# Softmax division moved from the probabilities to the attention outputs, with the row sums carried by DMA

**Trace summary.** How to read it: one execution, slowest core, us unless ns; L and a number is a source line. 1 busy time by engine, 2 the same in 40 slices (tenths; PEclk the granted TensorE clock), 3 DMA queues, 4 the chain that set the end, 5 groups by cost and what they waited for, 6 DMA issues and landing times. The chain is left out here.

```text
span 1655.2 us, 39171 instructions
## 1 busy us (share of the span) xinstructions
PE 1454.5 (88%) x11874; PEld 1026.9 (62%) x11874; DVE 1313.7 (79%) x2650; ACT 1300.1 (79%) x3991; POOL 853.7 (52%) x807
## 2 busy tenths in 40 slices
PE   1667899999899989999899989999899999997865
PEld 1335566767576766667576766767576666665544
DVE  2476998988889888998889888898889898887451
ACT  1374889898888979888788978888798989888281
POOL 2616466564636556464637566474646656452501
PEclk9859999999999999999999999999999999998878
DMA  6283776766666666766666676766666677665251
GB/s 210 89 188 93 159 150 138 156 142 148 137 151 139 143 140 136 156 148 143 139 144 148 145 135 142 148 146 144 136 133 154 139 152 149 139 154 104 77 89 26
DMA packets 597157, 228.03 MB, mean 138 GB/s; under 512 B 545600, under 2 KB 562896, under 8 KB 596432
## 3 DMA queue, kind: packets, MB, share of 16 engines
q1 hardware_dynamic: 587792, 220.29, 60.8%
q10 hardware_dynamic: 9152, 5.13, 1.1%
HBM read 19.82 MB, written 4.19 MB: 15 GB/s over the span
## 5 line engine op out<-in xcount | busy, mean ns | idle before, releaser
L914 ACT ACTIVATE ps_scores<-ps_scores,neg_max 128x256 f32<-128x256 f32 x1024 | 459.4, 454 | 64.7 <-DVE neg_max L801 63.3
L927 ACT ACTIVATE probs<-ps_scores,row_inv 128x256 f16<-128x256 f32 x1024 | 400.6, 479 | 115.6 <-DVE row_inv L807 103.2
L815 DVE SCALAR_TENSOR_TENSOR probs<-ps_scores,row_inv,probs 128x256 f16<-128x256 f32 x1024 | 423.4, 477 | 30.7 <-ACT probs L927 26.5
L1210 PE MATMUL ps_scores<-k_T,q_T 64*128 64x256 f32 x2048 | 302.4, 412 | 110.3 <-DVE probs L815 98.2
L801 DVE TENSOR_REDUCE neg_max<-ps_scores 128x4 f32<-128x1024 f32 x256 | 311.3, 1216 | 10.3 <-PE ps_scores L1210 9.9
L1210 PEld LDWEIGHTS ps_scores<-k_T,q_T 64*128 64x128 f32 x2048 | 185.5, 191 | 174.8 <-DVE probs L815 84.3
L628 POOL TENSOR_TENSOR rstd<-var_eps,minus_half 128x2 f32<-128x2 f32 x64 | 45.6, 712 | 402.7 <-DVE var_eps L740 383.2
L1230 PE MATMUL ps_o<-turned_space,v 128*64 128x256 f16 x3072 | 229.6, 288 | 9.4 <-DVE o_parts L795 5.9
L643 POOL TENSOR_TENSOR q_T<-x_cos,swap 128x512 f32<-128x512 f32 x128 | 162.1, 1267 | 139.5 <-DMA swap<-x_sin 127.0
L914 ACT ACTIVATION_READ_ACCUMULATOR ps_scores<-ps_scores,neg_max 128x1 f32 x1024 | 218.8, 214 | 0.0
L1230 PEld LDWEIGHTS ps_o<-turned_space,v 128*64 128x64 f16 x3072 | 155.2, 114 | 101.0 <-issue 85.9
(11 more groups left out here) (123 smaller groups left out, 3263.3 us busy)
## 6 DMA issues: line engine op xcount, KB each, us to landing
swap<-x_sin SPq DMA_DIRECT2D x512, 128.0 KB, 2.5
x_in<-in_x SPq DMA_DIRECT2D x16, 256.0 KB, 2.7
turned_space<-probs SPq DMA_TRANSPOSE x256, 4.4
out<-x_res ACTq DMA_DIRECT2D x16, 256.0 KB, 2.5
c_in<-in_ctx SPq DMA_DIRECT2D x16, 192.0 KB, 2.4
v<-in_L_xcond_sa_wq SPq DMA_DIRECT2D x1, 1024.0 KB, 9.8
h_T<-in_L_xcond_sa_wkv SPq DMA_DIRECT2D x1, 1024.0 KB, 11.1
turned_space<-in_L_xcond_sa_wkv SPq DMA_DIRECT2D x1, 1024.0 KB, 13.1
```

The costliest lines, as they stand in the source:

```text
L815: last = nc.vector.scalar_tensor_tensor(out=probs_16[j][:, 1, a * N:(a + 1) * N], in0=ps_scores[j][:, a * N:(a + 1) * N], scalar=row_inv[: ...
L914: last = nc.scalar.activation(block, block, ACT.Exp, bias=neg_max[:, j, a:a + 1], accum_out=row_sum[:, j, a:a + 1])
L927: last = nc.scalar.activation(probs_16[j][:, 0, a * N:(a + 1) * N], ps_scores[j][:, a * N:(a + 1) * N], ACT.Copy, scale=row_inv[:, j, a:a ...
L1210: last = nc.tensor.matmul(ps_scores[g % 2][:, at:at + N], q[rows, s, tt * P:(tt + 1) * P], k[rows, s, :], start=True, stop=True)
```

**Old kernel.**

| | before |
|---|---|
| time, median of 3 runs | 1656.67 us (1652.37 to 1658.17) |
| time of the profiled execution, and its span | 1657.69 us, 1655.2 us |
| TensorE busy | 1454.5 us (88%) |
| VectorE busy | 1313.7 us (79%) |
| ScalarE busy | 1300.1 us (79%) |
| GpSimd busy | 853.7 us (52%) |
| SyncE's DMA queue, share of the 16 DMA engines' span | 60.8% |
| from 600 to 1200 us: TensorE busy, granted clock, DMA share | 560.22 us, 0.99, 0.66 |
| GpSimd, 128x512: conversion to float16, subtraction | 609 ns, 1156 ns |

**Reference program.**

```python
def _attn(xq, ctx, wq, wkv, wo, bo):
    q = _heads(xq @ wq)
    k, v = jnp.split(ctx @ wkv, 2, axis=-1)
    ...
    q = _rope(q, sq, cq)
    k = _rope(k, sk, ck)
    sim = jnp.einsum('bhnd,bhmd->bhnm', q, k) * DH ** (-0.5)
    a = jax.nn.softmax(sim, axis=-1)
    o = jnp.einsum('bhnm,bhmd->bhnd', a, v)
    o = o.transpose(0, 2, 1, 3).reshape(xq.shape[0], xq.shape[1], MID)
    return o @ wo + bo
...
x = _attn(attn_in, attn_in, sa_wq, sa_wkv, sa_wo, sa_bo) + x
...
x = _attn(cross_in, ctx_n, ca_wq, ca_wkv, ca_wo, ca_bo) + x
...
h = jax.nn.gelu(ffn_in @ ff_w1 + ff_b1, approximate=False)
x = h @ ff_w2 + ff_b2 + x
```

**Patch.** Exponentials are no longer divided by their row sums. The scaled exponentials are split in one instruction on each of ScalarE and VectorE. The inverse row sums of a quad (128x8) go by DMA to a DRAM tensor with the query axis along the row, and by two further DMAs back to all partitions of each head; VectorE multiplies them in when it copies the quad's output from PSUM, ScalarE rounds that to the high part, and GpSimd makes the low part. The transposes are issued about one step later in the order. The feed-forward's hidden values are split in two float16 parts on GpSimd, the second weight matrix is split as well, and its product is made of three float16 products. The small vectors are packed on the host into three tensors, loaded by three DMAs in place of 28, and the order table is set anew.

```diff
-PAIR_TIME = {"step": 0, "max": 0.24, "exp": 0.61, "recip": 1.11, "probs high": 1.03, "probs low": 1.31, "turn": 1.19,
-             "pv": 3.04}
-QUAD_TIME = {"o high": 3.08, "o low": 3.45}
-
-UNIT_TIME = {"unit": 0.96, "parts": 1.21, "rope add": 3.48}
-NORM_TIME = {"stats": 0.5, "pow": 0.86, "norm": 1.35, "lnT": 2.49, "affine": 2.76, "bias": 2.58, "ln high": 3.48,
-             "ln low": 3.57}
-V_TIME = {"v copy": 0.02, "v high": 0.6, "v low": 0.78}
+PAIR_TIME = {"step": 0, "max": 0.24, "exp": 0.61, "recip": 1.21, "probs high": 1.023, "probs low": 1.27,
+             "turn": 2.14, "pv": 3.2}
+QUAD_TIME = {"o high": 3.69, "o low": 4.05, "turn inverse": 1.5, "spread inverse": 2.36, "o whole": 3.56}
+
+UNIT_TIME = {"unit": 0.75, "parts": 1.2, "rope add": 2.96}
+NORM_TIME = {"stats": 0.5, "pow": 0.51, "norm": 1.39, "lnT": 2.44, "affine": 2.77, "bias": 3.02, "ln high": 3.08,
+             "ln low": 3.25}
+V_TIME = {"v copy": 0.26, "v high": 0.72, "v low": 1.22}
 OUTPUT_TIME = {"residual": 0}
-GELU_TIME = 0.5
-
-EVEN_TIME = {"wo": [1.5, 3.38], "ln": 0.06, "ff": 2.99, "v": [4.62, 4.88, 6.69, 6.99], "hidden": [7.17, 8, 8.07,
-             9.12], "out": [9.97, 10.57], "store": 11.02}
-ODD_TIME = {"wo": [3.82, 4.52], "ctx": 0, "ln": 4.26, "v": [5.08, 5.6, 6.94, 7.8]}
+
+EVEN_TIME = {"wo": [1.69, 3.49], "ln": 0.25, "ff": 3.03, "v": [4, 4.02, 6.79, 9.48], "hidden": [7.54, 7.57, 8.97,
+             9.07], "out": [9.27, 10.83], "store": 11.61}
+ODD_TIME = {"wo": [3.48, 4.57], "ctx": 0, "ln": 4.52, "v": [5.22, 5.98, 6.9, 7.95]}
 SPLIT_TIME = 1.6
+HIDDEN_TIME = {"gelu": 0.42, "h split": 0.71}
...
+        row_inv = [sb(f"row_inv{i}", [P, 4 * TT]) for i in range(2)]
+        inv_row = [nc.dram_tensor(f"inv_row{i}", (4 * TT, P), F32, kind="Internal").ap() for i in range(2)]
+        inv_wide = [sb(f"inv_wide{i}", [P, CHUNK]) for i in range(2)]
+        o_whole = [sb(f"o_whole{i}", [P, CHUNK]) for i in range(2)]
...
+            def turn_inverse(b, quad):
+
+                j = quad % 2
+                sp.wait_ge(inv_made, pair(b, 2 * quad + 1))
+                sp.sem_inc(sp_passed, 1)
+                sp.wait_ge(o_made, quad_no(b, quad - 2))
+                sp.sem_inc(sp_passed, 1)
+                sp.dma_start(inv_row[j].rearrange("a n -> n a"), row_inv[j][:],
+                             allow_slow_non_contiguous=True).then_inc(inv_turned[j], 16)
+
+            def spread_inverse(b, quad):
+
+                j = quad % 2
+                sp.wait_ge(inv_turned[j], inv_dma(b, quad, 1))
+                sp.sem_inc(sp_passed, 1)
+                rows = inv_row[j].rearrange("(s i t) n -> i s (t n)", s=2, i=2)
+                for i in range(2):
+                    sp.dma_start(inv_wide[j][i * DH:(i + 1) * DH].rearrange("p (s n) -> p s n", s=2),
+                                 rows[i].unsqueeze(0).broadcast_to([DH, 2, N])).then_inc(inv_spread[j], 16)
...
+            def o_low(b, quad):
+
+                q = quad % (PAIRS // 2)
+                high, low = [o[:, 2 * q:2 * q + 2, :].rearrange("p a n -> p (a n)") for o in o_T]
+                pool.wait_ge(o_high_made, quad_no(b, quad))
+                nc.gpsimd.tensor_tensor(out=low, in0=o_whole[quad % 2][:], in1=high,
+                                        op=ALU.subtract).then_inc(o_T_ready, 1)
...
+            def hidden_split(b, x):
+
+                j = HIDDENS.index(x)
+                m = 2 * x[1]
+                high, low = [h[:, m:m + 2, :].rearrange("p m n -> p (m n)") for h in h_T]
+                pool.wait_ge(gelu_made, hidden_no(b, j))
+                pool.sem_inc(pool_passed, 1)
+                pool.wait_ge(bank_filled, filled(b - (1 if j < 4 else 0), BANK_USES.index(
+                    ("out", HIDDENS[j - 4][0], x[1] // 2))))
+                pool.sem_inc(pool_passed, 1)
+                nc.gpsimd.tensor_copy(high, h_whole[:, j % 2]).then_inc(hidden_high, 1)
+                pool.wait_ge(hidden_high, hidden_no(b, j))
+                nc.gpsimd.tensor_tensor(out=low, in0=h_whole[:, j % 2], in1=high,
+                                        op=ALU.subtract).then_inc(hidden_ready, 1)
...
-                nc.vector.scalar_tensor_tensor(out=after[:].rearrange(flat), in0=bank_of(w)[:], scalar=1.0 if x[0] == "out" else 1.0 / W_SCALE,
+                nc.vector.scalar_tensor_tensor(out=after[:].rearrange(flat), in0=bank_of(w)[:], scalar=1.0 / W_SCALE,
...
-            def o_low(b, quad):
-
-                q = quad % (PAIRS // 2)
-                high, low = [o[:, 2 * q:2 * q + 2, :].rearrange("p a n -> p (a n)") for o in o_T]
-                dve.wait_ge(o_high_made, quad_no(b, quad))
-                nc.vector.scalar_tensor_tensor(out=low, in0=ps_o[:], scalar=1.0 / P_SCALE, in1=high, op0=ALU.mult,
-                                               op1=ALU.subtract).then_inc(o_T_ready, 1)
+            def normalise(b, quad):
+
+                j = quad % 2
+                dve.wait_ge(pv_made, pair(b, 2 * quad + 1))
+                dve.wait_ge(inv_spread[j], inv_dma(b, quad, 2))
+                dve.wait_ge(o_T_ready, quad_no(b, quad - 2))
+                nc.vector.scalar_tensor_tensor(out=o_whole[j][:], in0=ps_o[:], scalar=1.0 / P_SCALE, in1=inv_wide[j][:],
+                                               op0=ALU.mult, op1=ALU.mult).then_inc(o_made, 1)
 
             def row_max(b, g):
 
@@ -803,20 +876,20 @@
 
             def row_inverse(b, g):
 
-                dve.wait_ge(sum_scaled, pair(b, g))
-                nc.vector.reciprocal(row_inv[:, g % NP, :], row_sum[:, g % NP, :]).then_inc(inv_made, 1)
+                quad, s = divmod(g, 2)
+                dve.wait_ge(probs_made, pair(b, g))
+                dve.wait_ge(inv_turned[quad % 2], inv_dma(b, quad - 2, 1))
+                nc.vector.reciprocal(row_inv[quad % 2][:, 2 * TT * s:2 * TT * (s + 1)],
+                                     row_sum[:, g % NP, :]).then_inc(inv_made, 1)
 
             def split_low(b, g):
 
                 j = g % 2
                 dve.wait_ge(probs_high, pair(b, g))
                 dve.wait_ge(turned[j], turned_no(b, g - 2))
-                for a in range(2 * TT):
-                    last = nc.vector.scalar_tensor_tensor(
-                        out=probs_16[j][:, 1, a * N:(a + 1) * N], in0=ps_scores[j][:, a * N:(a + 1) * N],
-                        scalar=row_inv[:, j, a:a + 1], in1=probs_16[j][:, 0, a * N:(a + 1) * N], op0=ALU.mult,
-                        op1=ALU.subtract)
-                last.then_inc(probs_low, 1)
+                nc.vector.scalar_tensor_tensor(out=probs_16[j][:, 1, :], in0=ps_scores[j][:], scalar=P_SCALE,
+                                               in1=probs_16[j][:, 0, :], op0=ALU.mult,
+                                               op1=ALU.subtract).then_inc(probs_low, 1)
...
-            for dst, src in vector_loads(t, bias_row, vec, ff_b1):
-                act.dma_start(dst, src, allow_slow_non_contiguous=True).then_inc(vectors_loaded, 16)
-            for x in "qk":
-                act.dma_start(rope_cos[x][:], t[f"rope_cos_{x}"]).then_inc(rope_loaded, 16)
-                act.dma_start(rope_sin[x][:], t[f"rope_sin_{x}"]).then_inc(rope_loaded, 16)
+            act.dma_start(columns[:], t["columns"]).then_inc(vectors_loaded, 16)
+            act.dma_start(bias_rows[:], t["bias_rows"].unsqueeze(0).broadcast_to(
+                [P, len(ROWS), D])).then_inc(vectors_loaded, 16)
+            act.dma_start(rope[:], t["rope"]).then_inc(rope_loaded, 16)
...
-                nc.scalar.activation(row_sum[:, j, :], row_sum[:, j, :], ACT.Copy,
-                                     scale=1.0 / P_SCALE).then_inc(sum_scaled, 1)
-
-            def split_high(b, g):
-
-                j = g % 2
-                act.wait_ge(inv_made, pair(b, g))
                 act.wait_ge(turned[j], turned_no(b, g - 2))
-                for a in range(2 * TT):
-                    last = nc.scalar.activation(probs_16[j][:, 0, a * N:(a + 1) * N], ps_scores[j][:, a * N:(a + 1) * N],
-                                                ACT.Copy, scale=row_inv[:, j, a:a + 1])
-                last.then_inc(probs_high, 1)
+                nc.scalar.activation(probs_16[j][:, 0, :], ps_scores[j][:], ACT.Copy,
+                                     scale=P_SCALE).then_inc(probs_high, 1)
...
-                act.wait_ge(bank_filled, filled(b - (1 if j < 4 else 0), BANK_USES.index(
-                    ("out", HIDDENS[j - 4][0], x[1] // 2))))
+                act.wait_ge(hidden_ready, hidden_no(b, j - 2))
                 for i in range(2):
-                    last = nc.scalar.activation(h_T[:, m + i, :], bank_of(w)[:, i * N:(i + 1) * N],
+                    last = nc.scalar.activation(h_whole[:, j % 2, i * N:(i + 1) * N], bank_of(w)[:, i * N:(i + 1) * N],
                                                 ACT.Gelu, bias=ff_b1[:, m + i:m + i + 1], scale=1.0 / W_SCALE)
                 last.then_inc(gelu_made, 1)
 
             def o_high(b, quad):
 
```

(118 more changed lines are left out.)

29 lines of the change are left out of this document (12 added, 17 removed).

**Outcome.** Change in run time: +39.3%.

The changed kernel took 2309.97 us (2300.36 to 2321.91) beside 1657.42 us for the kernel before on the same chip: 1.3932 times as long, with a 95% interval of 1.3894 to 1.397, or 653 us more. Its profiled execution has a span of 2306.0 us.

What follows compares the result with a forecast made beforehand. TensorE was taken to bound the kernel, busy in 93% of the steady stretch. Gains of 34 + 20 + 8 = 62 us, less about 8 us given back, led to 1602 us, range 1565 to 1650.

Steps and rivals of the forecast that it cites:

- the price of DMA: DMA queues, 61% busy: 128 four-byte moves with spreading join; crowded queues and a fuller GpSimd give back about 8 us.
- way to slower: Four-byte moves and spreads fill the queues; transposes land 1 us later per quad, 128 us, about 1720 us; slower 0.14.
- The feed-forward product: Second feed-forward product on TensorE: 256 products go from 0.465 us in float32 to 0.33 us in three float16 terms, about 34 us.
- The softmax chain: Softmax on ScalarE and VectorE: chain 1.4 us shorter per pair; 20 of the scores' 110 us wait won back.
- The start: Kernel start: three loads replace ScalarE's 22.6 us of issuing small loads; weights land about 14 us in, saving about 8 us.

**Why the prediction was wrong.**

The measured time is 2310 us, and 1602 us was predicted, with 1565 to 1650 us as range. The main cause of the outcome is the move that carries the inverse row sums to the query axis: it writes 1024 four-byte pieces per quad side by side into HBM, with neighbouring words coming from different partitions. With the same pieces written 64 bytes apart (the spreading then reads a table instead) the changed kernel took 1611 us. So 699 us hang on the place of 0.5 MB of data. This kernel, and the one with runs of 32 bytes named below, leave out the right inverses: no run is a complete kernel without the loss.

- *The step that failed* is the price of DMA. The prediction allowed "about 8 us given back for crowded DMA queues and a fuller GpSimd", with a load of 1024 four-byte pieces that had landed after 6.9 us as its only row, and it never turned pieces into a share of the 16 engines. Its way to slower, 1 us per quad and 1720 us in all, had the mechanism (full queues, late transposes) but not the size: the measured time lies 708 us above the forecast, 5.5 us per quad. The row it rested on was a load that reads such pieces from HBM and spreads them over SBUF; it said nothing of writes side by side. In the changed kernel the 4 KB took 10.6 us in one traced quad, and each piece took a DMA engine about 0.12 us longer than with the pieces apart ((35457 - 0.760 x 16 x 1609.2) us / 131072 = 121 ns).
- *How the pieces cost time*: in two ways. They fill the engines that the transposes share: with such pieces added to the kernel before, where no engine computes with them and SyncE hardly waits for them, the time rose from 1658 to 2052 us. And in the changed kernel SyncE stood 573 us waiting for the pieces to land before it issued the spreading, with the next transpose behind it in its queue; the prediction has no term for this wait. Without the wait and the spreading, but with the pieces, the kernel took 2034 us. So, from 1555 us without any inverse move, the pieces alone cost 479 us, and the wait and the spreading on top of them 276 us. Together they made TensorE wait 569 us for transposes ahead of the value products, where it had waited 3 us before, and ScalarE 756 us for the probability tiles that they free. TensorE's mean clock from 600 to 1200 us was 0.86 in place of 0.99 of full speed, and 0.99 again with the pieces apart.
- *The 33.5 MB of spreading, the later transposes and the new order* are not the cause by themselves: all of them are in the kernel of 1611 us, and in one of 1612 us that writes each partition's eight inverses as one run of 32 bytes. SyncE's wait is in both programs too, but it lasted only 2.5 and 0.2 us in all, so it costs time only behind slow pieces. The moves are not free, though: without both of them the kernel took 1555 us, 56 us less. How much of that is bytes and how much waiting was not separated.
- *The feed-forward product*, expected 34 us shorter: its three float16 terms do take 0.33 us (equal matmuls start at 799.98, 800.31 and 800.63 us without the inverse moves) for 0.465 us in float32. No run undid this part alone, so the 34 us themselves are worked out and not measured.
- *The softmax chain*: the two splits became 0.54 and 0.43 us shorter per pair (1.56 to 1.02 and 1.65 to 1.22), as estimated. But only 20 of 110 us of waiting ahead of the scores were counted as won back. Without the inverse moves 74 us were (110.3 to 35.9), partly repaid by 27 us more ahead of the value products (9.4 to 36.1). This term was too small.
- *The start*: the first scores come at 57.5 us (56.4 without the inverse moves) in place of 68.6, so 11 to 12 us earlier; 8 were counted.
- *The sum of the rest*: the change without its inverse moves is 103 us faster than the kernel before (1658 to 1555 us), where the gains had been summed to 62 us. So 1602 us came close to the 1611 us of the change with its pieces apart by two errors that cancel: gains 41 us too small, and 56 us of moves priced at 8 us together with GpSimd. GpSimd's 248 us of added work (853.7 to 1101.3 us busy) is in the kernel of 1555 us; what it cost there was not measured by itself.

A page of the Trainium skill bears on this. "DMA: Bandwidth & Descriptors", under "Rules for kernel authors", says that a DMA with a non-contiguous last dimension becomes one descriptor per element and that a transposition by a rearranged access pattern is far slower (it gives 19 times) than the hardware's transpose. This case's trace agrees on the descriptors, with 133488 more packets under 512 bytes for 131072 pieces; the factor of 19 is not shown by any run here. The same page, under "Specifications", names 512 bytes as the least size for full rate, with a read-modify-write below it. The runs show that size alone is not what costs: four-byte pieces 64 bytes apart in HBM added 10 ns of engine time each, and side by side 88 ns, although eight pieces still share 512 bytes when they are 64 bytes apart.

**What to carry to other kernels.**

Before adding a DMA of many small pieces, work out its time on the 16 engines as pieces times price and set it beside the room that the queue has left; where transposes or swaps on the path share the engines, a move that nothing waits for can still set the time. If the issuing queue waits for such a move, what it would issue next is late as well: count the landing time there too. Take the price from a row with the same direction and the same addresses: a load of such pieces is no measure for a store. Don't write the columns of a tile as adjacent four-byte words of HBM; write whole runs per partition, or keep the pieces at least 64 bytes apart where the reader allows it (no run here read such pieces back).

**What the runs showed of the hardware.**

Engine time per extra piece in the kernel before with 131072 pieces added. A queue's share of the 16 engines times 16 times the span is the time that its packets took, 0.608 x 16 x 1655.2 = 16102 us before; what is above that is put down to the pieces:

| piece | written to | time, us | engine time per piece |
|---|---|---|---|
| 4 bytes | HBM, side by side | 2051.75 | (0.849 x 16 x 2034.7 - 16102) / 131072: 88 ns |
| 4 bytes | HBM, 64 bytes apart | 1670.12 | (0.653 x 16 x 1663.9 - 16102) / 131072: 10 ns |
| 4 bytes | HBM, 512 bytes apart | 1670.68 | (0.650 x 16 x 1668.3 - 16102) / 131072: 10 ns |
| 64 bytes | HBM, side by side | 1664.17 | (0.663 x 16 x 1669.4 - 16102) / 131072: 12 ns |
| 4 bytes | SBUF, 8 bytes apart | 1670.15 | (0.645 x 16 x 1661.9 - 16102) / 131072: 8 ns |

Unexpected was that neither the number of pieces nor their size costs much by itself. That writes of several DMA engines to one small stretch of HBM wait for each other fits all rows, but it is not shown: the runs don't tell whether the engines must differ, nor whether the distance between pieces counts or the size of the whole region (4 KB side by side, 64 KB or more in the other HBM rows), nor where between 4 and 64 bytes of spacing the price falls. Nor is the price a constant: in the changed kernel without the spreading, at 2034 us, the same pieces took (1.025 x 16 x 2035.2 - 0.653 x 16 x 1553.2) / 131072 = 131 ns each, against the kernel without both moves. In that run of 2034 us the queue's share reads 102.5%, so the packets' times overlap on an engine: a share near 100% is not an exact limit, and the times per piece are packet times, not time in which an engine did nothing else.
